# Queries turned to tokens for their norm, and two small jobs moved to GpSimd

### Which function is being tuned?

```python
# attention, per batch b of 8 (S=512 tokens, D=256, 16 heads of hd=16)
q = q * jax.lax.rsqrt(jnp.mean(q * q, axis=-1, keepdims=True) + RMS_EPS)   # over the 16 of a head
...
y = gate * (q * memory) + (1.0 - gate) * v        # memory: a gated recurrence over tokens
return y.reshape(B, S, D) @ w_out.T
# feed-forward, hidden width 1024
h = jax.nn.silu(gate) * up
hn = rms_norm(h)                                  # over the 1024
return jnp.einsum('bsh,dh->bsd', hn, wq_p)
# around both
h = _layernorm(x, axis=-1) * (1 + ca) + sa
x = x + ga * _L0_attn_ref(h, ...)
h = _layernorm(x, axis=-1) * (1 + cb) + sb
x = x + gb * _L0_ffn_ref(h, ...)
```

### What was edited?

For batches 2 to 7 (batches 0 and 1 keep the old way):

- TensorE turns the queries themselves to tokens (`query_turn`, after tile 0) instead of summing squares after tile 1; ScalarE squares them from PSUM; VectorE sums them by head with one reduction of 1024 elements a partition, and makes the means and the seed; GpSimd makes the factor of the Newton steps.
- VectorE multiplies the turned queries by the reciprocal roots (`query_normalise`), TensorE turns the products back (`query_back`), and `combine` reads them from PSUM. ScalarE's widening falls away. The last two `low` of a pass come behind `query_normalise`.
- Of the seven additions that sum the squares of the hidden tiles, GpSimd does two and VectorE five.
- GpSimd adds the feed-forward output to x in two halves at two places, and in the last pass behind the layer norm's inverse roots.

```diff
-        QSUM_AT = 1
+        QSUM_AT = 0
+        OWN_ADDS = ((0, 2), (1, 3), (0, 4), (0, 1), (0, 6))
+        POOL_ADDS = ((6, 5), (6, 7))
 ...
+            def pool_squares(f):
+                pool.wait_ge(sq_ok, (added(f) + 1) * NH)
+                for k, (dst, src) in enumerate(POOL_ADDS):
+                    if k:
+                        pool.wait_ge(pool_acc, 2 * added(f) + k)
+                    pool.tensor_tensor(hid[:, dst], hid[:, dst], hid[:, src], ALU.add).then_inc(pool_acc, 1)
 ...
                 if not peeled(f):
                     pool.wait_ge(h1_ok, b * NC + NC)
-                    second_residual(f - 2)
+                    pool_squares(f - 1)
                 second_shift(f)
+                if not peeled(f):
+                    second_residual(f - 2, slice(NT // 2, NT))
                 if not last:
                     inverse_std_shift(b + 1)
                 if not peeled(f):
                     hidden_rs(f - 1)
                 query_norm(b)
-                if last:
-                    second_residual(f - 1)
+                if not last:
+                    second_residual(f - 1, slice(0, NT // 2))
                 if last:
                     for n in range(2):
                         inverse_std(1, b + n, slice(2 * n, 2 * n + 2))
+                    second_residual(f - 1)
                     hidden_rs(f)
 ...
-                    act.activation(q_sq[:, h], src, ACT.Square, scale=scale)
+                    if not plain(b):
+                        act.activation(q_sq[:, h], src, ACT.Square, scale=scale)
                     ins = act.activation(q_t[:, h], src, ACT.Copy, scale=scale)
 ...
+            def query_squares(b):
+                act.wait_ge(q_turned, b - 1)
+                for h in range(NC):
+                    ins = act.activation(q_sq[:, h], turn[h][:, :], ACT.Square)
+                ins.then_inc(q_squared, 1)
 ...
-                    if m == QSUM_AT and b is not None and not first:
-                        query_ms(b)
+                    if m == QSUM_AT and b is not None:
+                        if not first:
+                            query_squares(b)
 ...
-                    if m == WIDEN_AT and b is not None:
+                    if m == WIDEN_AT and first:
                         query_widen(b)
 ...
+            def query_sum(b):
+                dve.wait_ge(q_squared, b - 1)
+                dve.tensor_reduce(q_ms[:, :], q_sq[:, :, :].rearrange("p c (q e) -> p (c q) e", e=HD), AX.X,
+                                  ALU.add).then_inc(q_summed, 1)
+
+            def query_mean_seed(b):
+                dve.wait_ge(q_summed, 2 * b - 3)
+                dve.tensor_scalar(q_ms[:, :], q_ms[:, :], 1.0 / HD, RMS_EPS, ALU.mult, ALU.add).then_inc(q_summed, 1)
+                dve.wait_ge(q_summed, 2 * b - 2)
+                dve.tensor_scalar(seed[:, :], q_ms[:, :].bitcast(i32), 1, -1, ALU.logical_shift_right,
+                                  ALU.bitwise_xor).then_inc(seed_ok, 1)
+
+            def query_normalise(b):
+                dve.wait_ge(qrs_ok, b + 1)
+                for h in range(NC):
+                    n = QN // NC
+                    dve.tensor_tensor(q_sq[:, h].rearrange("p (q e) -> p q e", e=HD),
+                                      turn[h][:, :].rearrange("p (q e) -> p q e", e=HD),
+                                      q_rs[:, h * n:(h + 1) * n].unsqueeze(2).to_broadcast([P, n, HD]),
+                                      ALU.mult).then_inc(q_scaled, 1)
 ...
-                    dve.tensor_tensor(q_t[:, h], q_t[:, h], memory[:, h], ALU.mult).then_inc(v_at, 1)
+                    dve.tensor_tensor(q_t[:, h], turn[h][:, :] if plain(b) else q_t[:, h], memory[:, h],
+                                      ALU.mult).then_inc(y_mul, 1)
 ...
-                    if m == QSUM_AT and b is not None and not first:
-                        query_seed(b)
+                    if m == 1 and b is not None and not first:
+                        query_sum(b)
+                    if m == 2 and b is not None and not first:
+                        query_mean_seed(b)
 ...
-                    add_squares(f - 1, range(FIRST_ADDS, len(ADDS)))
+                    own_squares(f - 1, range(FIRST_ADDS, len(OWN_ADDS)))
 ...
-                ffn_tiles(f, b, None if last else b + 1, lows=lows)
-                query_scale(b)
+                ffn_tiles(f, b, None if last else b + 1, lows=lows, late=not last)
+                query_normalise(b)
+                if not last:
+                    for m in range(NH - 2, NH):
+                        low(f, m)
                 combine(b)
 ...
+            def query_turn(b):
+                pe.wait_ge(proj_read, b * NM + NM)
+                for h in range(NC):
+                    for j in range(NT):
+                        mm = pe.transpose(turn[h][:, j * P:(j + 1) * P], q_t[:, h, j * P:(j + 1) * P], ident[:, :])
+                mm.then_inc(q_turned, 1)
+
+            def query_back(b):
+                for h in range(NC):
+                    pe.wait_ge(q_scaled, b * NC + h + 1)
+                    for j in range(NT):
+                        mm = pe.transpose(turn[h][:, j * P:(j + 1) * P], q_sq[:, h, j * P:(j + 1) * P], ident[:, :])
+                    mm.then_inc(qrs_ps, 1)
 ...
             def ffn_out(f, b):
-                query_spread(b)
                 early, rest = range(NH - 2), range(NH - 2, NH)
                 down(f, (0,), early)
                 down(f, (2,), early)
+                query_back(b)
                 down(f, (0,), rest)
                 down(f, (1,))
-                pe.wait_ge(q_scaled, b * NC + NC)
+                pe.wait_ge(y_mul, b * NC + NC)
                 ln_turn1(b + 1)
                 output_projection(b)
 ...
                     gate_up(b - 1, m, b)
                     if m == QSUM_AT:
-                        query_sums(b)
+                        query_turn(b)
```

More of the change, by code:

```diff
@@ L227, in adaln_attention_ffn_kernel @@
         qwide_ok = sem("qwide_ok")
+        q_turned, q_squared, q_summed, nms_ok, y_mul = (
+            sem("q_turned"), sem("q_squared"), sem("q_summed"), sem("nms_ok"), sem("y_mul"))
         y_ok, wo_ps, x1_ok, wga_ok = sem("y_ok"), sem("wo_ps"), sem("x1_ok"), sem("wga_ok")
@@ L233, in adaln_attention_ffn_kernel @@
         sq_ok, acc_ok, sums_ps = sem("sq_ok"), sem("acc_ok"), sem("sums_ps")
+        pool_acc = sem("pool_acc")
         down_ps, f_scaled, out_ok, last_out = sem("down_ps"), sem("f_scaled"), sem("out_ok"), sem("last_out")
@@ L321, in gate_of, with plain @@
             return gates[:, which, bass.ds(b, 1)]
+        def plain(b):
+            return not isinstance(b, int) or b >= 2
         def peeled(f):
@@ L400, in query_norm @@
                 n0 = b * 3 * STEPS
+                if plain(b):
+                    pool.tensor_tensor(q_nms[:, :], q_ms[:, :], half_neg[:, 0:1].to_broadcast([P, QN]), ALU.mult).then_inc(nms_ok, 1)
+                    pool.wait_ge(nms_ok, b - 1)
                 pool.tensor_tensor(q_rs[:, :].bitcast(i32), seed[:, :], seed_add[:, :].to_broadcast([P, QN]), ALU.add).then_inc(newton, 1)
@@ L416, in hidden_rs, with second_residual @@
                 pool.tensor_tensor(hid_rs[:, :], hid_ms[:, :], half_neg[:, :], ALU.pow).then_inc(hrs_ok, 1)
-            def second_residual(f):
+            def second_residual(f, tiles=slice(0, NT)):
                 pool.wait_ge(f_scaled, 4 * f + 4)
-                xs = x_of(f)
-                pool.tensor_tensor(xs, xs, ffn_g[:, :, :], ALU.add).then_inc(out_ok, 1)
+                xs = x_of(f)[:, tiles]
+                ins = pool.tensor_tensor(xs, xs, ffn_g[:, tiles, :], ALU.add)
+                if tiles.stop == NT:
+                    ins.then_inc(out_ok, 1)
+            def pool_squares(f):
[4 more added lines that the diff above has]
+                    pool.tensor_tensor(hid[:, dst], hid[:, dst], hid[:, src], ALU.add).then_inc(pool_acc, 1)
             def step(b, f, last=False):
@@ L898, in combine @@
                 for h in range(NC):
-                    dve.wait_ge(q_scaled, b * NC + h + 1)
+                    if plain(b):
+                        dve.wait_ge(qrs_ps, b * NC + h + 1)
+                    else:
+                        dve.wait_ge(q_scaled, b * NC + h + 1)
                     if h == 0:
                         dve.wait_ge(gated_ok, (b + 1) * 2 * NC)
-                    dve.tensor_tensor(q_t[:, h], q_t[:, h], memory[:, h], ALU.mult).then_inc(v_at, 1)
+                    dve.tensor_tensor(q_t[:, h], turn[h][:, :] if plain(b) else q_t[:, h], memory[:, h],
+                                      ALU.mult).then_inc(y_mul, 1)
                 for h in range(NC):
-                    dve.wait_ge(v_at, b * V_AT + 5 * NC + h + 1)
+                    dve.wait_ge(y_mul, b * NC + h + 1)
                     dve.tensor_tensor(q_t[:, h], q_t[:, h], gv[:, h], ALU.subtract).then_inc(y_ok, 1)
-            V_AT = 6 * NC
+            V_AT = 5 * NC
```

(28 more changed lines are left out.)

### What did one profiled run look like?

One profiled execution on the slowest core, in us unless ns is written; L12 is line 12 of the kernel. 1 busy time (PEld: TensorE's weight loads), 2 busy tenths in 40 slices (PEclk: granted clock), 3 DMA queues, 4 the chain that ended last, 5 costly groups with the idle time before them and its releaser, 6 DMA issues.

```text
span 408.6 us, 6892 instructions
## 1 busy us (share of the span) xinstructions
PE 382.7 (94%) x2252; PEld 238.0 (58%) x2257; DVE 359.1 (88%) x748; ACT 286.3 (70%) x510; POOL 122.2 (30%) x192
## 2 busy tenths in 40 slices
PE   4879799988899999999999999999999999989995
PEld 4434555633746658555855486458645774548454
DVE  5499989897999699989998999989998998797886
ACT  3468795867486396979777886878697869650491
POOL 4041561062120152406060606060515140451300
PEclk9699899989999999999999999999999999999999
DMA  7993011000000000100010001000100010010001
GB/s 268 394 361 111 1 24 82 2 1 0 2 0 2 1 2 0 53 1 2 2 51 0 0 0 51 0 0 0 51 0 0 0 52 0 0 54 2 29 24 51
DMA packets 13589, 17.07 MB, mean 42 GB/s; under 512 B 488, under 2 KB 12288, under 8 KB 13312
## 3 DMA queue, kind: packets, MB, share of 16 engines
q1 hardware_dynamic: 13568, 16.80, 11.9%
HBM read 12.59 MB, written 4.21 MB: 41 GB/s over the span
## 4 chain that ended last, share of the span: by engine, by line
PE 78%; DVE 6%; ACT 6%; issue 6%; POOL 1%; DMA 1%; POOLq 0%; DVEq 0%; SPq 0%; ACTq 0%
PE ring L1307 25%; PE ring L1373 19%; PE rows L1400 12%; PE ring L1356 7%; PE turn L1287 4%; PE rows L1336 3%; PE ring L1380 2%; PE rows L1259 1%; PE turn L1346 1%; DVE wraw L929 1%; DVE hidden_all L936 1%; ACT xn L625 1%; PE turn L1395 1%; DMA x_all<-in_L_attn_x_dram 1%; ACT hidden_all L505 1%
## 5 line engine op out<-in xcount | busy, mean ns | idle before, releaser
L1373 PE MATMUL ring<-ffn_in,wguT 128*128 128x512 f16 x512 | 115.5, 382 | 3.3 <-DVE wraw L929 1.7
L1373 PEld LDWEIGHTS ring<-ffn_in,wguT 128*128 128x128 bf16 x512 | 49.9, 99 | 64.5 <-ACT wraw L600 4.0
L1307 PE MATMUL ring<-h_hi,win_hi 128*128 128x512 f16 x160 | 60.6, 379 | 1.5 <-ACT hidden_all L490 1.5
L1307 PE MATMUL ring<-h_hi,win_lo 128*128 128x512 f16 x160 | 60.6, 379 | 0.0
L1307 PE MATMUL ring<-h_lo,win_hi 128*128 128x512 f16 x160 | 60.6, 379 | 0.0
L600 ACT ACTIVATE wraw<-ring,now_f 128x512 f32<-128x512 f32 x64 | 43.9, 685 | 23.0 <-PE ring L1373 22.3
L929 DVE SCALAR_TENSOR_TENSOR wraw<-ring,now_f,wraw 128x512 f32<-128x512 f32 x64 | 47.7, 746 | 9.8 <-PE ring L1373 5.7
L1400 PE MATMUL rows<-wprojT,hidden_all 128*128 128x256 bf16 x480 | 55.2, 273 | 0.9 <-DVE hidden_all L936 0.9
L1400 PEld LDWEIGHTS rows<-wprojT,hidden_all 128*128 128x128 f16 x480 | 46.7, 98 | 7.8 <-DVE hidden_all L936 1.7
L936 DVE TENSOR_TENSOR hidden_all<-wraw,hidden_all 128x512 f16<-128x512 f32 x64 | 47.3, 740 | 1.2 <-ACT hidden_all L606 1.1
L606 ACT ACTIVATE hidden_all<-wraw 128x512 f16<-128x512 f32 x64 | 39.8, 622 | 2.1 <-DVE wraw L929 2.0
(11 more groups left out here) (224 smaller groups left out, 708.0 us busy)
## 6 DMA issues: line engine op xcount, KB each, us to landing
x_all<-in_L_attn_x_dram SPq DMA_DIRECT2D x8, 512.0 KB, 9.8
out_dram<-x_all SPq DMA_DIRECT2D x7, 512.0 KB, 3.0
wraw<-in_L_ffn_w_gate_up_dram SPq DMA_DIRECT2D x1, 2048.0 KB, 12.9
gates<-gate_rows_dram SPq DMA_DIRECT2D x2, 1024.0 KB, 4.7
ffn_in<-in_L_wmod_dram SPq DMA_DIRECT2D x3, 512.0 KB, 7.3
wraw<-in_L_ffn_w_proj_dram SPq DMA_DIRECT2D x1, 1024.0 KB, 9.2
recur<-in_L_attn_w_in_dram SPq DMA_DIRECT2D x1, 768.0 KB, 5.5
recur<-in_L_attn_w_in_dram SPq DMA_DIRECT2D x2, 256.0 KB, 5.7
```

The costliest lines, as they stand in the source:

```text
L1307: mm = pe.matmul(ring[n % 4][:, :], w, r[:, h, :], start=(k == 0), stop=(k == 5))
L1373: mm = pe.matmul(ring[2 * ((m + 1) % 2) + which][:, :], wguT[:, h, at:at + P], r[:, h, :], start=(k == 0), stop=(k == 3))
```

### What were the times without the change?

| what | us |
|---|---|
| time, median of 3 (range) | 411.25 (410.05 to 411.48) |
| the profiled execution: its time, its span | 410.29, 408.6 |
| busy in the span: PE, DVE, ACT, POOL | 382.7, 359.1, 286.3, 122.2 |
| one loop pass (218.00 to 260.35): PE, DVE, ACT, POOL busy | 42.35, 39.47, 33.95, 14.42 |
| granted TensorE clock in that pass | 1.00 |

### What happened to the run time?

Run time went up by 1.6%.

The changed kernel took 416.84 us (415.63 to 416.95) beside 410.65 us for the kernel before: a ratio of 1.016, with a 95% interval of 1.0131 to 1.0189. It is slower by about 6 us.

The account below looks back on a forecast made before the run. TensorE seemed to bound the loop, but VectorE, nearly level in the expansion, would hold it up: five full passes at 1.5 us add 7.5 to 411.25, the last roughly balancing, for about 418.5 us (range 411.5 to 422.5).

Parts of the forecast that it names:

- VectorE is nearly level with TensorE in the expansion, although the chain of waits shows only TensorE: In the expansion, VectorE runs gapless from the seed to the sixth low, with 0.5 us of slack before the contraction.
- The turn before tile 1 delays the second hidden from 3.57 to about 4.8 us after the start of the expansion: Query turn between tiles 0 and 1, then ScalarE's two squares before tile 1's silu: second hidden from 265.68 to about 266.9.
- The forecast's price of about 0.7 us: In the expansion, ScalarE squares two halves of the turned queries before tile 1's silu, at about 0.7 us each.
- The reduction adds about 1.15 us: In VectorE's stretch before the sixth low, a reduction twice as wide as a 0.69 us operation adds about 1.15 us.
- The contraction starts 0.6 us later, and the turn back adds 0.87: 1.5 us a pass: TensorE waits for the sixth low, then does the turn back behind the contraction's first part: about 1.5 us more a pass.
- The term for the start: At the end of the expansion, the contraction starts 0.6 us later than before, held by the sixth low.
- The additions that VectorE hands to GpSimd return little: The two additions lie outside the expansion stretch, where TensorE does not wait for VectorE, so they return little.
- The last pass roughly balances, by GpSimd's output addition leaving it: In the last pass, delay and memory exchange behind the turn back are roughly balanced by GpSimd's output addition leaving.
- TensorE's 0.81 us: TensorE's work saved per pass; if VectorE keeps ahead, six passes give 406.5 us (faster by over 0.5%: 0.13).

### Why was the prediction right, and where its steps were off?

The forecast was 418.5 us (411.5 to 422.5), slower; the kernel took 416.84 us. The main cause: in each pass TensorE waits 1.87 us for VectorE during the expansion (its eight tiles of the feed-forward layer), where before it waited for nothing, and the work it was spared (0.81 us) is lost in that wait. VectorE makes a `hidden` and a `low` of each tile, and the contraction on TensorE starts when six lows are done. With VectorE's reduction cut from 1024 elements to 64 and everything else left alone (the sums of the query norm are then left out), the kernel took 410.9 us and a pass 42.56 instead of 43.56 us; with the query turn and the reduction only moved one place later it took 412.4 us and 42.74.

- *VectorE is nearly level with TensorE in the expansion, although the chain of waits shows only TensorE.* Right, and the step on which all else rested. In the kernel before, VectorE ran without a gap from the seed of the query norm to the end of the sixth low, 0.5 us ahead of the contraction. In the changed kernel that low ends 0.66 us later after the start of the expansion, so TensorE has to wait.
- *The turn before tile 1 delays the second hidden from 3.57 to about 4.8 us after the start of the expansion, since ScalarE squares before its silu.* Right in kind, too large, and with the wrong releaser. It came at 4.44 us, and what VectorE waited for (1.13 us) was TensorE's tile 1, put back by the 0.87 us turn. ScalarE's squares took 0.594 us each and were done in time, but only just: the silu behind them ended at 270.02, 0.14 us before the hidden began. The Trainium skill, page "ScalarE: Activation LUTs", section "What ACT_TABLE_LOAD costs", gives about 93 ns more for each scale or bias held in a per-partition operand. The trace agrees: 0.594 us for the square with an immediate scale, 0.688 for the silu with a per-partition scale. The forecast's price of about 0.7 us was read from a row with two such operands (0.776).

```profile
268.36 1.09 ACT L617 ACTIVATE query<-turn 128x512 f32<-128x512 f32 x2 [1.05 <-PE turn L1424]
269.33 0.69 ACT L633 ACTIVATE wraw<-ring,now_f 128x512 f32<-128x512 f32 x1
```

- *The reduction adds about 1.15 us.* Right: 1.21, with the next instruction 1.13 behind it. From 64 to 1024 elements it grew from 0.21 to 1.21 us, 1.04 ns an element. The Trainium skill, page "VectorE: DVE Perf Modes", section "The perf-mode tier table (the rule you actually need)", lists this reduction with no mode faster than the basic one. The 1.04 ns an element here are no sign of a faster one.
- *The contraction starts 0.6 us later, and the turn back adds 0.87: 1.5 us a pass.* The term for the start was mis-sized: it measured 0.18 us, about 0.4 less, as the second hidden came 0.35 us earlier than forecast and the rest of the stretch was 0.1 shorter. The turn back added its 0.87, and the contraction, in two pieces, 0.17 more, a term that the forecast did not have. Together 1.23 us a pass, and about 6.2 us in five against 7.5 forecast. So the two misses in part cancel, which is luck. Two slips of the working cost little: TensorE, by the forecast's own rows, is ready for the contraction at about 276.8 and not 277.5, which the forecast does not use further, as VectorE ends later in either case; and 411.25 + 7.5 is 418.75, put as about 418.5.
- *The additions that VectorE hands to GpSimd return little.* Right. With GpSimd's part undone the kernel took 417.0 us, and a pass 43.56 us as in the change. In the change VectorE instead waits 1.08 us for the inverse root of the hidden norm, and in four passes a small VectorE instruction is held up by 0.61 us beside one of GpSimd's half additions.
- *The last pass roughly balances, by GpSimd's output addition leaving it.* The balance is right (62.12 against 61.80 us from the last expansion to the end); the reason is wrong, so that it came out is luck in part. In the kernel before a low of the last pass took 2.47 us, beside this addition on GpSimd:

```profile
361.33 2.36 POOL L421 TENSOR_TENSOR x_all<-x_all,ffn_g 128x1024 f32<-128x1024 f32 x1
...
361.77 2.47 DVE L936 TENSOR_TENSOR hidden_all<-wraw,hidden_all 128x512 f16<-128x512 f32 x1
```

  But with the addition put back behind the new query norm, no VectorE instruction was held: the Newton steps end later, at about 370.4, and the addition, from 370.37 on, falls behind the sixth low (368.79 to 369.47) and beside products that read PSUM. The contraction began 16.45 us after the start of the expansion with the addition put back and without, against 17.50 in the kernel before. It was the later time of the addition that helped, not its move. What the last pass gains there, 1.05 us, it loses behind: from the start of the contraction to the output projection, with the turn back and the wait for the products between them, it took 5.14 us instead of 3.70. With the addition put back, the sixth low and the addition stand so:

```profile
368.79 0.68 DVE L995 TENSOR_TENSOR hidden_all<-wraw,hidden_all 128x512 f16<-128x512 f32 x1
```
```profile
370.37 2.36 POOL L433 TENSOR_TENSOR x_all<-x_all,ffn_g 128x1024 f32<-128x1024 f32 x1
```

What stays open: whether TensorE's 0.81 us can be had at all. With the short reduction and the later turn together, VectorE still kept it waiting 0.61 us, and the kernel, which then leaves the sums of the query norm out, took 409.3 us (0.994 to 1.0001 of the kernel before). Why the contraction takes 0.17 us more in two pieces, no run shows.

### What carries over to other kernels?

An engine that owns the whole chain of waits can have a second one right behind it: before work is moved, take the stretch between two meetings of the engines and measure the second engine's gapless run in it, since here its 0.5 us of slack in 16.4, and a wait of 1.41 us inside the stretch that the new work filled, were all that could be used, whatever it idled elsewhere in the pass. Work taken from that engine outside the stretch does not pay for work put into it. Removing two causes of one wait need not give the sum, as the stretch starts anew at the engines' next meeting.

### What did the runs show of the hardware?

Beside a GpSimd addition of 2.36 us, one VectorE instruction with both inputs in SBUF took 2.47 us instead of 0.68 (the two lines on the last pass above). In the loop of the changed kernel a half of that addition ran beside products that read one input from PSUM, and these kept their usual length:

```profile
282.74 1.28 POOL L433 TENSOR_TENSOR x_all<-x_all,ffn_g 128x512 f32 x1
```
```profile
282.82 1.29 DVE L916 TENSOR_TENSOR query<-turn,q_rs 128x512 f32<-128x512 f32 x2
284.03 1.28 DVE L998 TENSOR_TENSOR hidden_all<-wraw,hidden_all 128x512 f16<-128x512 f32 x2
```

The two lows behind them, with both inputs in SBUF, began at 284.03, as the addition ended, and did not meet it. The Trainium skill, page "GPSIMD Engine Reference", section "1. Specifications", says that GpSimd shares its SBUF interfaces with VectorE and that they contend where a VectorE instruction has two SBUF inputs or runs in a 2-port mode. These rows fit the first; no run here varied it alone.

A smaller collision does come and go with the addition. In four passes of the changed kernel a VectorE instruction of 128x4, with one input, took 0.78 or 0.79 us instead of 0.17 and ended as the half of the addition beside it ended. With GpSimd's part undone, GpSimd adds in one piece and earlier, and none of the 17 such instructions took more than 0.171 us.

```profile
254.29 1.28 POOL L433 TENSOR_TENSOR x_all<-x_all,ffn_g 128x512 f32 x1
254.80 0.79 DVE L850 TENSOR_SCALAR var_eps<-meanvar 128x4 f32<-128x4 f32 x1
```
```profile
256.45 0.17 DVE L847 TENSOR_SCALAR var_eps<-meanvar 128x4 f32<-128x4 f32 x1
```

The set-up ahead of the loop differs from execution to execution, and TensorE's clock with it. Nineteen runs of the kernel before went from 408.83 us at a mean granted TensorE clock of 0.994 to 412.2 us at 0.979. In three profiled executions a difference stands ahead of the loop. Between 10 and 20 us the granted clock was 0.67 in that of the kernel before and 0.83 in that of the change, both a mean of the 1.2 and 2.4 GHz levels, and 1.00, the 2.4 GHz level throughout, in that with the short reduction. Ahead of it TensorE had run the same 26 instructions in all three, busy for 4.65, 5.05 and 5.77 us; no run varied this, so what set the level is not shown. The first expansion of the loop began at 135.11, 134.95 and 131.88 us. In the passes compared here the clock was 1.00, so their lengths compare better than single times do.
